# Mixing the pixels before the patch transform, in plain 32-bit matmuls, and the transform on four 64x64 quarters of TensorE

## The diff under test

The order of the two linear steps is turned round. `mix` now takes the pixels (`xt`, channels on the partitions, a new layout from the host) as the weights and the scaled `w_in` as the moving operand, in three plain 32-bit matmuls of 384 columns per pair; the result has pixels on the partitions. ScalarE copies it to `u_buf`, in 32 bits. `forward` follows behind, once for a group of two pairs: four 32-bit matmuls of 64x64 weights and 384 columns, each on a quarter of the array (`tile_position`), patch a of both pairs into bank a. A strip's 17th pair makes a group alone and stands in both halves. VectorE filters two tiles per group (154 in all, 145 before). `bx_hi`, `bx_lo`, the split of `w_in`, the matmul that subtracts and VectorE's subtractions are gone. `mix` runs two pairs ahead and, unlike `forward` before, needs the statistics. The inverse has the same number of matmuls of as many columns, from tiles in another order.

```diff
@@ -53,19 +53,13 @@
 STRIP_PAIRS = PARTS * NPAIR + 1
 PAIRS = OWN * STRIP_PAIRS + 2 * NPAIR + 1
 UNITS = -(-PAIRS // UNIT)
-AHEAD = 3
-BXRING = AHEAD + 2
-TFRING = 2 * NPAIR + 1
-
-
-LOW_BY_VECTOR = range(AHEAD, 2 * STRIP_PAIRS + NPAIR)
-
-
-def rests_before(n):
-
-    return n - len(range(LOW_BY_VECTOR.start, min(max(n, LOW_BY_VECTOR.start), LOW_BY_VECTOR.stop)))
-
-F_BANKS, M_BANKS, O_BANKS = 3, 2, 3
+AHEAD = 2
+URING = AHEAD + 3
+TFRING = 2 * NPAIR + 4
+TWO = EDGE * EDGE
+
+
+F_BANKS, M_BANKS, O_BANKS = 2, 3, 3
...
+
+
+def group_of(n):
+
+
+    return n // STRIP_PAIRS * (NPAIR * PARTS // 2 + 1) + n % STRIP_PAIRS // 2
+
+
+def ends_group(n):
+
+    return n == PAIRS - 1 or group_of(n + 1) != group_of(n)
+
+
+def tiles_of(g):
+
+
+    return [2 * group_of(n) + a for n in pairs_of(g) if ends_group(n) for a in range(2)]
+
+
+def part_of_tile(t):
+
+    return next(g for g in range(GROUPS_X) if t in tiles_of(g))
...
@@ -288,16 +304,14 @@
         acc = sb("acc", [P, KT, SR, SIDE])
         y = sb("y", [P, KT, SR, SIDE])
         xt = sb("xt", [P, XRING, UNIT, CH])
-        bx_hi = sb("bx_hi", [P, BXRING, CH], F32R)
-        bx_lo = sb("bx_lo", [P, BXRING, CH], F32R)
+        u_buf = sb("u_buf", [P, URING, CH])
         tmp = sb("tmp", [P, TMPS, SR, SIDE])
         g1_hi = sb("g1_hi", [P, SR, SIDE], F32R)
         g1_lo = sb("g1_lo", [P, SR, SIDE], F32R)
         g2 = sb("g2", [P, SR, SIDE], F32R)
         pool_s = sb("pool_s", [P, 2])
         tf = sb("tf", [P, TFRING, CH])
-        wi_hi = sb("wi_hi", [P, KT, CH], F32R)
-        wi_lo = sb("wi_lo", [P, KT, CH], F32R)
+        wi_s = sb("wi_s", [P, KT, CH])
         wo1_hi = sb("wo1_hi", [P, CH], F32R)
         wo1_lo = sb("wo1_lo", [P, CH], F32R)
...
@@ -437,8 +449,8 @@
         def bank(use):
             return ps[:, F_BANKS + M_BANKS + use % O_BANKS]
 
-        def dft_bank(n):
-            return ps[:, n % F_BANKS, 0:CH]
+        def dft_bank(a):
+            return ps[:, a, 0:CH]
 
         def mix_bank(n):
             return ps[:, F_BANKS + n % M_BANKS, 0:CH]
...
@@ -613,7 +625,7 @@
                                               start=(c == 0), stop=(c == KT - 1))
                 mm.then_inc(gp, 1)
 
-            def forward(n):
+            def mix(n):
 
                 if n >= PAIRS:
                     return
@@ -621,55 +633,46 @@
                 if q == 0:
                     pe.wait_ge(xt_in[u % XRING], (u // XRING + 1) * 16)
 
-                wait(pe, lo_ready, n - F_BANKS + 1)
+                wait(pe, u_ready, n - M_BANKS + 1)
                 for k in range(KT):
-                    mm = nc.tensor.matmul(dft_bank(n)[:, k * P:(k + 1) * P],
-                                          xt[:, u % XRING, q, k * P:(k + 1) * P], dft_s[:],
+                    if n == 0:
+
+                        pe.wait_ge(wi_scaled, k + 1)
+                    mm = nc.tensor.matmul(mix_bank(n), xt[:, u % XRING, q, k * P:(k + 1) * P], wi_s[:, k],
                                           start=(k == 0), stop=(k == KT - 1))
                 mm.then_inc(b_done, 1)
 
-            def rest(n):
-
-                if n >= PAIRS or n in LOW_BY_VECTOR:
-                    return
-                if n == 0:
-                    pe.wait_ge(diag_ready, 1)
-
-                pe.wait_ge(bx_ready, n + 1)
-                nc.tensor.matmul(dft_bank(n), minus_one[:], bx_hi[:, n % BXRING], start=False, stop=True,
-                                 skip_group_check=True).then_inc(rest_done, 1)
-
-            def mix(n):
-
-
-                pe.wait_ge(lo_ready, n + 1)
-
-                wait(pe, tf_ready, n - M_BANKS + 1)
-                for k in range(KT):
-                    hi = bx_hi[:, n % BXRING, k * P:(k + 1) * P]
-                    lo = bx_lo[:, n % BXRING, k * P:(k + 1) * P]
-                    if n == 0:
-
-                        pe.wait_ge(wi_split, 2 * (k + 1))
-                    nc.tensor.matmul(mix_bank(n), hi, wi_hi[:, k], start=(k == 0), stop=False)
-                    nc.tensor.matmul(mix_bank(n), hi, wi_lo[:, k], start=False, stop=False)
-                    mm = nc.tensor.matmul(mix_bank(n), lo, wi_hi[:, k], start=False, stop=(k == KT - 1))
-                mm.then_inc(a_done, 1)
+            def forward(n):
+
+
+                group = group_of(n)
+                pe.wait_ge(u_ready, n + 1)
+
+                wait(pe, tf_ready, 2 * group)
+                pair = (n - 1, n) if group_of(n - 1) == group else (n, n)
+                for a in range(2):
+                    rows = slice(a * TWO, (a + 1) * TWO)
+                    for j in range(2):
+                        cols = slice(j * TWO, (j + 1) * TWO)
+                        mm = nc.tensor.matmul(dft_bank(a)[cols], dft_s[rows, rows],
+                                              u_buf[rows, pair[j] % URING], start=True, stop=True,
+                                              tile_position=(a * TWO, j * TWO))
+                mm.then_inc(f_done, 1)
 
             def through_mixing(n):
 
-                forward(n + AHEAD)
-                mix(n)
-                rest(n + AHEAD - 1)
+                mix(n + AHEAD)
+                if ends_group(n):
+                    forward(n)
 
             by_patch = dftt_s[:].rearrange("f (a r c) -> f a r c", a=2, c=EDGE)
 
             def inverse(S, p, k):
 
                 g = S * PARTS + p
-                pairs = pairs_of(g)
+                tiles = tiles_of(g)
                 if k == 0:
-                    pe.wait_ge(tf_ready, pairs[-1] + 1)
+                    pe.wait_ge(tf_ready, tiles[-1] + 1)
                     if g == 0:
 
                         pe.wait_ge(beta_ready, 1)
...
@@ -677,31 +680,34 @@
                 use = USE["t", S, p, k]
 
                 wait(pe, emptied, use - O_BANKS + 1)
-                for q in range(NPAIR):
+                for at, tile in enumerate(tiles[:NPAIR]):
+                    two, a = divmod(at, 2)
                     o = t_bank(S, p, k)
                     if S == OWN:
 
-                        o = o[:, 0, q * 2 * EDGE:(q + 1) * 2 * EDGE].rearrange("p (a c) -> p a c", a=2)
+                        o = o[:, 0].rearrange("p (g j a c) -> p g j a c", j=2, a=2, c=EDGE)[:, two, :, a]
                         px = by_patch[:, :, 0]
                     else:
-                        o = o[:, :, q * EDGE:(q + 1) * EDGE]
-                        px = dftt_s[:]
-                    mm = nc.tensor.matmul(o, tf[:, pairs[q] % TFRING, k * P:(k + 1) * P], px,
+                        o = o[:, a * EDGE:(a + 1) * EDGE, two * 2 * EDGE:(two + 1) * 2 * EDGE]
+                        o = o.rearrange("p r (j c) -> p j r c", j=2)
+                        px = by_patch
+                    mm = nc.tensor.matmul(o, tf[:, tile % TFRING, k * P:(k + 1) * P], px,
                                           start=True, stop=True)
                 mm.then_inc(d_done, 1)
 
             def inverse_right(S):
 
                 use = USE["right", S]
-                pairs = pairs_of(min((S + 1) * PARTS, GROUPS_X) - 1)
+                tiles = tiles_of(min((S + 1) * PARTS, GROUPS_X) - 1)[NPAIR:]
                 wait(pe, emptied, use - O_BANKS + 1)
-
-                px = (by_patch[:, 0, 0, 0:2] if S == OWN
-                      else dftt_s[:].rearrange("f (r c) -> f r c", c=EDGE)[:, :, 0])
                 for k in range(KT):
-                    mm = nc.tensor.matmul(bank(use)[:, k * SR:k * SR + px.shape[1]],
-                                          tf[:, pairs[NPAIR] % TFRING, k * P:(k + 1) * P], px,
-                                          start=True, stop=True)
+                    for a, tile in enumerate(tiles[:1] if S == OWN else tiles):
+
+                        px = by_patch[:, 0, 0, 0:2] if S == OWN else by_patch[:, 0, :, 0]
+                        first = k * SR + a * EDGE
+                        mm = nc.tensor.matmul(bank(use)[:, first:first + px.shape[1]],
+                                              tf[:, tile % TFRING, k * P:(k + 1) * P], px,
+                                              start=True, stop=True)
                 mm.then_inc(d_done, 1)
 
             def outward(w, m, n):
...
@@ -747,12 +753,10 @@
                     mm.then_inc(summed, 1)
 
 
-            for n in range(AHEAD):
-                forward(n)
-                if n < AHEAD - 1:
-                    rest(n)
             for n in range(2):
                 group_sum(n, 4 + n)
+            for n in range(AHEAD):
+                mix(n)
             for n in pairs_of(0):
                 through_mixing(n)
...
@@ -772,24 +776,15 @@
 
         @block.scalar
         def _(act):
-            def evacuate_forward(n):
+            def evacuate_mixed(n):
 
                 if n >= PAIRS:
                     return
                 act.wait_ge(b_done, n + 1)
-
-                wait(act, a_done, n - BXRING + 1)
-                nc.scalar.activation(bx_hi[:, n % BXRING], dft_bank(n), ACT.Identity).then_inc(bx_ready, 1)
-
-            def evacuate_rest(n):
-
```

(67 more changed lines are left out.)

## What the kernel has to compute

```python
x = x + conv(gn(x))          # x: (2, 384, 256, 256), gn: group norm over the whole image, 32 groups

def conv(x):
    t = einsum('bchw,oc->bohw', x, w_in)                  # 384 -> 384 channels (mixing)
    tp = t.reshape(b, 384, h // 8, 8, w // 8, 8)
    tf = rfft2(tp, axes=(3, 5)) * fft_filter              # each 8x8 patch, a filter for each channel
    t = irfft2(tf, s=(8, 8), axes=(3, 5)).reshape(b, 384, h, w)
    t = depthwise_conv3x3(t, w_dw)
    x1, x2 = t[:, :192], t[:, 192:]
    return einsum('bchw,oc->bohw', gelu(x1) * x2, w_out)  # 192 -> 384 channels
```

## Baseline

| | |
|---|---|
| time, median of 3 runs | 948.92 us (947.36 to 952.03) |
| profiled execution | 945.8 us, span 944.0 us |
| spans of the cores | 937.2 to 944.0 us |
| TensorE busy (matmuls) | 609.2 us, 65% |
| VectorE busy | 811.3 us, 86% |
| ScalarE busy | 403.9 us, 43% |
| share of the last chain | TensorE 51%, DMA 26%, VectorE 16% |
| granted clock of TensorE | 0.989 of full speed on the slowest core |

### Its profile

The page is one execution under the profiler, slowest core; times in us unless marked ns, Lnnn a source line. Parts: engine busy times, 40 slices in busy tenths (PEclk is TensorE's granted clock), DMA queues, the critical chain, the costliest instruction groups (busy, mean ns, idle before and its releaser), DMA issues.

```text
span 944.0 us, 10207 instructions; the slowest of 8 cores (937.2 to 944.0 us)
## 1 busy us (share of the span) xinstructions
PE 609.2 (65%) x3761; PEld 563.0 (60%) x3761; DVE 811.3 (86%) x881; ACT 403.9 (43%) x688; POOL 74.4 (8%) x83
## 2 busy tenths in 40 slices
PE   0000000000020499999999999999999999998996
PEld 0000000000010499898998999999999999998555
DVE  4788887779878739898899999999999999996886
ACT  0000000000010024545777778778679678774242
POOL 0000000000000000011022011120120210210001
PEclk9999999999999999999999999999999999998898
DMA  9999999999999322236599599797798897795367
GB/s 259 346 345 344 335 343 344 337 345 345 331 341 324 119 68 68 64 70 98 111 172 183 122 233 206 207 223 171 189 265 207 206 219 194 183 200 166 89 178 209
DMA packets 61493, 206.68 MB, mean 219 GB/s; under 512 B 27828, under 2 KB 29956, under 8 KB 41732
## 3 DMA queue, kind: packets, MB, share of 16 engines
q1 hardware_dynamic: 43348, 157.46, 49.9%
q0 software_dynamic: 18096, 48.57, 28.7%
HBM read 155.68 MB, written 25.17 MB: 192 GB/s over the span
## 4 chain that ended last, share of the span: by engine, by line
PE 51%; DMA 26%; DVE 16%; issue 5%; ACT 1%; SPq 1%; DVEq 0%; ACTq 0%
DMA t_buf<-in_x_all 26%; PE ps L689 8%; PE ps L626 8%; PE ps L654 7%; PE ps L655 7%; PE ps L656 7%; DVE acc L1149 6%; DVE y L1061 5%; PE ps L721 2%; PE ps L722 2%; PE ps L723 2%; PE ps L725 2%; PE ps L724 2%; PE ps L744 2%; PE ps L639 2%
## 5 line engine op out<-in xcount | busy, mean ns | idle before, releaser
L1149 DVE SCALAR_TENSOR_TENSOR acc<-t_buf,taps,acc 128x2048 f32<-128x2048 f32 (+4 forms) x224 | 387.8, 1738 | 3.6
L626 PE MATMUL ps<-dft_s,xt 128*128 128x128 f32 x870 | 124.8, 281 | 250.8 <-DMA xt<-in_x_px 250.8
L1061 DVE BATCH_NORM_STATS2 y<-t_buf 128x6 f32<-128x512 f32 x384 | 236.8, 681 | 57.8 <-DMA t_buf<-in_x_all 57.2
L626 PEld LDWEIGHTS ps<-dft_s,xt 128*128 128x128 f32 x870 | 118.8, 196 | 256.9 <-DMA xt<-in_x_px 251.9
L782 ACT ACTIVATE bx_hi<-ps 128x384 fp32r<-128x384 f32 x145 | 71.9, 496 | 300.1 <-PE ps L626 296.3
L654 PE MATMUL ps<-wi_hi,bx_hi 128*128 128x384 f32 x435 | 160.3, 369 | 3.6 <-DVE tf L1114 2.3
L655 PE MATMUL ps<-wi_lo,bx_hi 128*128 128x384 f32 x435 | 147.9, 340 | 0.0
L656 PE MATMUL ps<-wi_hi,bx_lo 128*128 128x384 f32 x435 | 147.8, 340 | 0.0
L689 PE MATMUL ps<-dftt_s,tf 128*128 128x128 f32 (+1 forms) x816 | 106.6, 275 | 7.5 <-DVE tf L1114 7.5
L1114 DVE TENSOR_TENSOR tf<-ps,fil 128x384 f32<-128x384 f32 x145 | 80.1, 554 | 36.2 <-PE ps L656 34.5
L689 PEld LDWEIGHTS ps<-dftt_s,tf 128*128 128x128 f32 x816 | 103.0, 191 | 10.8 <-DVE tf L1114 10.7
(11 more groups left out here) (74 smaller groups left out, 628.7 us busy)
## 6 DMA issues: line engine op xcount, KB each, us to landing
t_buf<-in_x_all SPq DMA_DIRECT2D x94, 1024.0 KB, 16.1
xt<-in_x_px SPq DMA_DIRECT2D x72, 384.0 KB, 4.8
y<-in_x_own POOLq DMA_DIRECT2D x18, 1024.0 KB, 12.6
out<-y SPq DMA_DIRECT2D x18, 1024.0 KB, 6.5
tmp<-tmp POOLq DMA_DIRECT2D x12, 1024.0 KB, 8.9
acc<-tmp POOLq DMA_DIRECT2D x12, 1024.0 KB, 8.4
t_buf<-in_x_all SPq DMA_DIRECT2D x8, 256.0 KB, 15.1
y<-in_x_own POOLq DMA_DIRECT2D x3, 600.0 KB, 13.1
```

What stands on the lines that cost most here:

```text
L626: mm = nc.tensor.matmul(dft_bank(n)[:, k * P:(k + 1) * P], xt[:, u % XRING, q, k * P:(k + 1) * P], dft_s[:], start=(k == 0), stop=(k == KT ...
L1061: ins = nc.vector.bn_stats(bnst[:, at:at + 6], ring[:, n % RING, i * BN:(i + 1) * BN])
L1149: nc.vector.scalar_tensor_tensor(dst, src, weight, dst, ALU.mult, ALU.add).then_inc(tap[k], 1)
```

## Timing with the edit

New time over old: 1.055, so slower.

The changed kernel took 1003.08 us (median of 4 runs, 999.37 to 1004.57), against 948.92 us (median of 3 runs, 947.36 to 952.03) for the kernel before on the same chip. The ratio is 1.055, 95% interval 1.052 to 1.058: slower by about 52 us (54 us between the two medians). The forecast was 966 us (935 to 1015 was the range in the text), so the direction was right and the forecast change was a third of what came.

The account below looks back on a forecast made before the run. The prediction took TensorE and VectorE to bound the kernel together. Pairs +38 us, slack -12, VectorE's saving -11 and the lost head start +2 gave +17, so 966 us, range 935 to 1015.

Parts of the forecast that it names:

- Both engines nearly full: From 450 to 800 us TensorE and VectorE bound the kernel together, busy 345.1 and 337.5 of 350 us.
- 12 of 38 us of added work vanish in slack: Pairs add 38 us (+0.40 for 34 early, +0.22 for 111 later); some 12 disappear in both engines' slack.
- Mixing in plain 32-bit at 1.98 us per pair: TensorE's mixing alone: three plain matmuls of 384 columns, two records each at 0.33 us, 1.98 us per pair.
- Quarters overlapping by half, 1.3 us per two pairs: TensorE's transform of two pairs: 8 records, 2.64 us one after another, 0.66 fully overlapped; half expected, 0.65 per pair.
- the 2.63 of the forecast: TensorE's time per pair in us, mixing 1.98 plus transform 0.65, against 2.23 early and 2.41 later before.
- the sum: Terms for the whole kernel, 38 - 12 - 11 + 2 = +17 us.
- VectorE's 13.6 us saved, of which 11 would show: VectorE loses 34 subtractions (18.6 us), gains 9 filter multiplications of 0.55 us; all early, perhaps 11 us show.
- No head start over the statistics: At the start, three transforms no longer run ahead of the statistics: +2 us.
- ScalarE's saving off the path: ScalarE's saving lies off the path; it has no term in the total.

## Looking back

### Why the prediction had the direction and missed the size

**The cause.** The changed kernel is about 52 us slower (ratio 1.055; medians 1003.1 and 948.9 us), and most of that is not work. By my estimate from the starts in the traces, TensorE's work behind the statistics grew by only some 15 us (588 to 603), but its waits grew from about 28 to 54 us (the idle time that the traces mark, from 21 to 42), and its stretches at half clock cost 12 us more. The waits come from handing over two pairs at a time in an order of instructions that was set for one pair at a time. Two shifts in that order, with the same arithmetic, took the kernel from 5.5% above the old one to 1.4% above (958.6 against 945.1 us, one run): 38 of the 52 us. With the transform done pair by pair in a whole-array matmul, which costs TensorE 0.23 us more per pair, the kernel was 20 us faster than with the quarters (981.7 us), and TensorE's idle time was that of the kernel before (20 us behind the statistics, 21 before).

**Both engines nearly full: right, and it mattered more than was counted.** From 560 to 840 us TensorE of the old kernel was busy for 280.0 of 280 us and VectorE for 271.7. One more matmul of 0.175 us per pair, 25.4 us in all, made the old kernel 18.5 us slower (967.0 us). The forecast let 12 of 38 us of added work vanish in slack; in this run about a quarter vanished, in the early strips. That step was nearly right.

**Mixing in plain 32-bit at 1.98 us per pair: right.** It takes 2.03 us.

**Quarters overlapping by half, 1.3 us per two pairs: wrong, in the change's favour.** They take 0.80 us. The text argued that the two records of one quarter must follow each other, and expected half. They do follow each other, but the first records of all four quarters start within 0.02 us, and 0.35 us after the last of these the second ones start, again within 0.02 us. The Trainium skill states in "TensorE: Matmul & The Clock Gate" (Part 3: Packing small matmuls — row/col tiling) that small matmuls at different tile positions run concurrently in the array. By that rule, the trace agrees: eight records in 0.80 us, against 2.64 one after another and 0.64 for one pair on the whole array. A pair therefore costs 2.43 us and not the 2.63 of the forecast, and the pairs add 9 us of work and not 38. The right edge of the strips, put at nothing, adds 5 us by the starts: its inverse leaves 12 small records a strip there, 6 before.

**The step that failed: the sum.** It added up work and put the growth of the waits, and of the time at half clock, at nothing; the runs showed about 26 and 12 us. With the measured 2.43 us per pair, and slack for a third of the added work as in the forecast, the same sum gives 949 + 9 - 3 - 11 + 2 = 946 us, a little faster than before and 57 us from what was measured. So it was luck that the direction came out right: 29 of the 38 us that the pairs were to add did not come, and waits that the sum did not have took their place. What the sum left out were places where one engine meets another:

- *The inverse waits for the filtering.* TensorE transforms a group at the end of its second pair, and then has one mixing (2.0 us) before it wants the filtered tiles. VectorE has to finish a tap of up to 2.3 us and then filters two tiles (1.0 us). These waits of TensorE are 14.9 us, 7.5 before. With the first inverse of each part one slot later they are gone, and the kernel took 985.1 us.
- *The output product waits for a bank.* ScalarE stands at a product until a DMA into `acc` has landed (8.6 us from issue to landing in the median, 11.1 in the place shown; ScalarE waits 31 us in all, 20 before, up to 7.5 us at a time), the evacuations of the banks stand behind it, and TensorE waits 14.9 us for them, 1.2 before. With that product two slots later this wait is zero, the middle strips, 70.6 to 76.2 us long, fall to an even 69.3, and the kernel took 984.1 us.
- *The clock.* On the slowest core each of the seven longest stops behind the first mixing (2.8 to 5.0 us) has a stretch at 1.2 GHz with it: at 656 us, after 3.7 us of waiting, the granted clock is 0.50 and the mixing of a pair takes 3.3 us and not 2.0. Time at half clock behind the statistics was 13 us before and 41 us after in the median of the cores. The Trainium skill describes this in "TensorE: Matmul & The Clock Gate" (HAM oscillation — how this bites in real kernels): a wait long enough lets the clock of TensorE fall, and the work behind the wait starts slow, at every such wait again. By that rule, the trace agrees, with a mean granted clock of 0.979 to 0.980 in place of 0.993 to 0.994.

**VectorE's 13.6 us saved, of which 11 would show: wrong.** The subtractions are gone (35 of them, one ahead of the 34 that were counted), but all lay in the first strips, where TensorE now needs 0.20 us more per pair and both engines wait for each other; strips 1 and 2 grew from 62.1 and 62.9 to 68.6 and 69.5 us. Even with both shifts in the order they took 64.1 and 65.2 us, so none of the saving shows. From 356 to 450 us VectorE is busy for 64.6 us, 86.3 before, in part because its first tap now comes 14 us later on the clock of the profile. VectorE's wait for the transform grew from 35 to 77 us.

**No head start over the statistics: right in kind, too small.** The forecast gave it 2 us. VectorE's first filtering comes 15.5 us behind the statistics, 8.5 before, and its first tap 44.9 us behind them, 37.6 before. Before, the first pairs had been transformed ahead, and one mixing of 3 us was enough for the first filtering; now TensorE mixes four pairs in 9.8 us before its first transform. Five of those first mixing records start 0.64 us apart and not 0.32, but the kernel before had a slow start too (0.32 us and not 0.175 for its first records), so that is little of the difference. The profile's granted clock reads 1.00 at both places.

**ScalarE's saving off the path: half right.** It brought no gain that the runs show, but ScalarE itself came onto the path, by its order and not by its 354 us of work.

**What stays open.** The last 1.4% with both shifts in place, 13.5 us, is about the 15 us of added work: the middle strips take 67.9 us with TensorE busy all the time at full clock, against 66.6. Which part is the pairs, the right edge (5 us more by the starts) or the first output matmul of a slot was not separated; that one holds TensorE for 0.34 us behind a transform and 0.52 us behind a mixing, and held it for 0.23 us behind the mixing in the kernel before. The two shifts were not tried on the kernel before, so they are priced here against an old order that might gain from them too; its waits at the same two places were 7.5 and 1.2 us. Why the wait at ScalarE's product is longer in every second strip was not tried either, and the kernel with both shifts rests on one run.

### What to carry to other kernels

When the unit of a handover between engines with fixed orders doubles, price the meeting points and not only the work: list for each wait what lies between producer and consumer, and what stands behind it in each queue. Here both engines were nearly full, so freeing VectorE of 14 us won nothing that showed, while new waits of TensorE cost their length and then a stretch at half clock. Move the waits apart in the order before judging such a change; here two lines were worth 38 of 52 us.

### What the runs showed of the hardware

- Four plain 32-bit matmuls of 64x64 weights and 384 columns on the four quarters take 0.80 us together, with eight records, where one 128x128 matmul of as many columns takes 0.64 us with two. Here two of the four read one pair's data and two the other's from the same partitions; how much of the extra 0.16 us comes of that was not separated.
- Recorded matmul durations mislead: the rounded 32-bit matmuls of 384 columns are recorded with 0.34 us and start 0.175 us apart, while plain ones are recorded with 0.51 us and start 0.33 us apart. The busy time of TensorE (609 us before, 635 after) hides that it waited for about 26 us more by the starts.
- With 96 us of work taken from TensorE its mean granted clock was 0.96 and not 0.98: it stood idle for 69 us behind the statistics, 42 with the full work, and was at half clock for 80 us, not 41.
